# Domain products as sixteen 32x32 tiles per group in place of four 128x128 products with zero blocks

## The diff under test

`dW` keeps only the sixteen 32x32 matrices of a group, stacked four to a partition quarter, and its zeros are no longer written or waited for. The bias product becomes four, one for each quarter of output rows, and the four 128x128 products become sixteen 32x32 ones, on the diagonal tiles of the array.

```diff
-        dW = sb("dW", [NP, B // Q, Q, A])
+        dW = sb("dW", [NP, B // Q, A])
...
                 if w == 6:
                     sp.wait_ge(s["zeros_done"], 1)
                     ld(sp, eobd[:, :, :, :, :].rearrange("p g h q o -> p (g h q o)"), zeros[:, :], "eobd_zero")
-                    ld(sp, dW[:, :, :, :].rearrange("p (c h) q o -> p c (h q o)", h=H),
-                       zeros[:, :].rearrange("p (c n) -> p c n", c=1).broadcast_to([NP, NQ, TQ]), "dW_zero")
...
                 if w == 16:
                     sp.wait_ge(s["dwd_done"], 16)
-                    sp.wait_ge(s["dW_zero"], 16)
                 if 16 <= w < 16 + Q:
                     q = w - 16
-                    ld(sp, dW[A * q:A * q + A, :, q, :],
+                    ld(sp, dW[A * q:A * q + A, :, :],
                        dw_dram.rearrange("(h q) (a o) -> q a h o", q=Q, a=A)[q], "dW_done")
...
-                mm(bk[1][:, 0:H * S], brow3[:, i, :], in_group[:, :, :].rearrange("k g s -> k (g s)"), start=True, stop=False)
+                for q in range(Q):
+                    rows = slice(A * q, A * q + A)
+                    mm(bk[1][rows, 0:H * S], brow3[:, i, rows], in_group[:, :, :].rearrange("k g s -> k (g s)"), start=True,
+                       stop=False)
                 for h in range(H):
-                    last = mm(bk[1][:, h * S:(h + 1) * S], dW[:, H * i + h, :, :].rearrange("p q o -> p (q o)"),
-                              hid[:, i % 2, h * S:(h + 1) * S], start=False, stop=(h == H - 1))
+                    for q in range(Q):
+                        rows = slice(A * q, A * q + A)
+                        last = mm(bk[1][rows, h * S:(h + 1) * S], dW[rows, H * i + h, :],
+                                  hid[rows, i % 2, h * S:(h + 1) * S], start=False, stop=(h == H - 1))
                 last.then_inc(s["eo_mm"], 1)
```

More of the change, by code:

```diff
@@ L160, in cond_seq_program @@
             sorted_done
-            dG_done dwd_done dW_zero dW_done bias_mm bias_done bpd_done brow3_done in_group_done eobd_done eobd_zero zeros_done down_done hid_done
+            dG_done dwd_done dW_done bias_mm bias_done bpd_done brow3_done in_group_done eobd_done eobd_zero zeros_done down_done hid_done
             eo_mm up_done bst2_done mv2_done ve2_done rstd2_done nmean2_done
```

## The program it belongs to

```python
# layer 1: rotation of feature pairs; layer 2: expert MLP 128 -> 512 -> 128, residual, layer norm
# layer 3, per sample b, A = 32, D = 128
hidden = gelu(einsum('bsd,ad->bsa', x, down_W) + down_b)
Wsel = expert_W[domain_id]                      # one 32x32 matrix for each sample
hidden = einsum('bsa,boa->bso', hidden, Wsel) + expert_b[domain_id] + domain_emb[domain_id]
x = layernorm(einsum('bsa,da->bsd', hidden, up_W) + up_b + x) * ln_gamma + ln_beta
# layer 4: x + strength(x) * (x @ M + bias), with M from two orthogonalised 128x32 matrices
```

## Baseline

| what | value |
|---|---|
| median time | 171.51 us |
| profiled execution, its own time / its span | 170.61 / 168.6 us |
| TensorE (PE) busy | 148.9 us, 88% |
| VectorE / ScalarE / GpSimd busy | 111.7 / 108.6 / 107.7 us |
| granted clock of TensorE, mean | 0.953 |
| transfer of the zeros of `dW` | 2048.0 KB, 10.4 us to landing |
| four transfers of the blocks of `dW` | 128.0 KB each |
| eight L859 records at full clock (chain, from 25.93 us) | 0.95 us |
| eight L973 records (chain, from 130.69 us) | 0.87 us |
| eight L959 records (chain, from 131.56 us) | 0.36 us |
| GpSimd's `rstd2` (L318) of groups 0, 1, 2, 3 starts at | 120.89, 124.12, 128.22, 132.10 us |
| GpSimd's `rstd2` (L318) of groups 4, 5, 6, 7 starts at | 137.30, 142.51, 147.72, 152.91 us |
| TensorE's `up` (first L987) of groups 0, 1, 2, 3, 4 starts at | 118.08, 121.47, 124.94, 128.37, 133.16 us |

### One profiled run, no edit

How to read it: one execution, slowest core, us unless ns; L and a number is a source line. 1 busy time by engine, 2 the same in 40 slices (tenths; PEclk the granted TensorE clock), 3 DMA queues, 4 the chain that set the end, 5 groups by cost and what they waited for, 6 DMA issues and landing times.

```text
span 168.6 us, 4339 instructions
## 1 busy us (share of the span) xinstructions
PE 148.9 (88%) x1217; PEld 138.3 (82%) x1217; DVE 111.7 (66%) x523; ACT 108.6 (64%) x333; POOL 107.7 (64%) x208
## 2 busy tenths in 40 slices
PE   6778799986999999999999999998999999962850
PEld 2467699976999999999999999986898999962850
DVE  0667757691788787878798887532348578693650
ACT  3045456852778888787888767655699889855310
POOL 5144127972677878797877772322259999999962
PEclk9999999997899999999999999999999999999555
DMA  4999236997383996454454443000000010111131
GB/s 101 380 378 377 95 107 196 307 298 288 88 291 124 226 203 193 130 147 136 116 166 128 124 123 77 6 0 4 0 0 4 2 63 28 41 62 62 62 120 67
DMA packets 14008, 22.43 MB, mean 133 GB/s; under 512 B 5865, under 2 KB 6306, under 8 KB 13858
## 3 DMA queue, kind: packets, MB, share of 16 engines
q1 hardware_dynamic: 11932, 16.39, 32.0%
q0 software_dynamic: 1584, 5.24, 9.1%
q10 hardware_dynamic: 470, 0.53, 1.1%
HBM read 17.16 MB, written 2.65 MB: 117 GB/s over the span
## 4 chain that ended last, share of the span: by engine, by line
PE 69%; DMA 10%; POOL 7%; DVE 5%; issue 3%; ACT 3%; POOLq 1%; ACTq 0%; SPq 0%
PE bank L841 20%; PE bank L859 20%; DMA wi<-in_l_w 7%; PE bank L987 4%; PE bank L973 4%; DMA xg<-in_x,gi 3%; PE bank L868 3%; PE bank L829 3%; POOL out L336 2%; PE bank L854 2%; POOL x2k L331 2%; PE bank L779 2%; PE bank L997 2%; PE bank L1021 2%; POOL x2k L329 1%
## 5 line engine op out<-in xcount | busy, mean ns | idle before, releaser
L434 ACT ACTIVATE hT<-bank,vecW 128x128 f32<-128x128 f32 x152 | 43.7, 371 | 5.4 <-PE bank L841 4.9
L841 PE MATMUL bank<-xT,wi 128*128 128x128 f32 x304 | 42.8, 286 | 2.9 <-DMA wi<-in_l_w 2.2
L859 PE MATMUL bank<-wo,hT 128*128 x304 | 43.1, 286 | 0.0
L841 PEld LDWEIGHTS bank<-xT,wi 128*128 128x128 f32 x304 | 39.3, 202 | 3.5 <-DMA wi<-in_l_w 2.3
L859 PEld LDWEIGHTS bank<-wo,hT 128*128 128x128 f32 x304 | 37.8, 195 | 0.5
L282 POOL TENSOR_TENSOR gsv<-Zp,phalf 64x1 f32<-64x1 f32 x32 | 22.9, 715 | 23.4 <-DVE Zp L649 23.2
L417 ACT ACTIVATE x1T<-bank,vecW 128x128 f32 x38 | 17.5, 460 | 14.9 <-PE bank L868 14.8
L294 POOL TENSOR_TENSOR rstd<-ve,mhalf 128x1 f32<-128x1 f32 x38 | 21.0, 553 | 3.2
L645 DVE BATCH_NORM_STATS2 bst<-bank 128x6 f32<-128x128 f32 x38 | 10.9, 288 | 11.4 <-PE bank L859 11.3
L614 DVE SCALAR_TENSOR_TENSOR xr<-xg,tr,xr 128x128 f32<-128x128 f32 x40 | 16.4, 422 | 0.6 <-ACT xr L377 0.6
L661 DVE TENSOR_SCALAR y<-bank,mv,rstd 128x128 f32<-128x128 f32 x38 | 15.1, 397 | 0.6 <-POOL rstd L294 0.6
(11 more groups left out here) (209 smaller groups left out, 296.8 us busy)
## 6 DMA issues: line engine op xcount, KB each, us to landing
wi<-in_l_w SPq DMA_DIRECT2D x38, 256.0 KB, 3.0
wo<-in_l_w SPq DMA_DIRECT2D x1, 2048.0 KB, 10.2
dW<-zeros SPq DMA_DIRECT2D x1, 2048.0 KB, 10.4
prm<-in_params SPq DMA_DIRECT2D x1, 852.5 KB, 5.7
dw_by_batch<-dG SPq DMA_DIRECT2D x1, 512.0 KB, 3.9
dW<-dw_by_batch SPq DMA_DIRECT2D x4, 128.0 KB
eobd<-zeros SPq DMA_DIRECT2D x1, 256.0 KB, 3.0
cst<-in_const_f ACTq DMA_DIRECT2D x1, 193.5 KB, 5.8
```

The costliest lines, as they stand in the source:

```text
L434: act.activation(hT[:, w % 2, c * NP:(c + 1) * NP], half(w, c), ACT.Gelu, bias=vecW[:, c, w:w + 1]).then_inc(s["gelu_done"], 1)
L841: last = mm(half(w, c), wi[:, w % NWI, c * D:(c + 1) * D], xT[:, w, :], start=True, stop=True)
L859: last = mm(OT[w % 3][:, 0:NP], hT[:, w % 2, c * NP:(c + 1) * NP], wo[:, bass.ds(e, 1), c * D:(c + 1) * D].rearrange("p o d -> p (o d)"), ...
```

## A guess before measuring

The prediction took TensorE as full up to 115 us and GpSimd as nearly saturated from layer 3's third group on. It summed 171.5 - 3.9 + 1.35 = 168.9 us and predicted 168.8 us, range 166.8 to 171.8.

## Measured

The kernel now needs 2.7% less time.

The kernel after takes 165.99 us (median of four runs, 165.54 to 167.02), against 171.49 us before (four runs): a ratio of 0.9726, 95% interval 0.9663 to 0.9789. The profiled executions took 170.61 us before and 165.54 us after. The ratios here are taken over the fast runs of both kernels, without those over 1.5% above the fastest, and are not the quotients of the medians, which would be 0.968 here.

What follows compares the result with a forecast made beforehand.

Steps and rivals of the forecast that it cites:

- The wait and what follows it: Window after the zeros of dW: removing them wins back 2.15 us of TensorE waiting plus 0.86 + 0.5 + 0.4, together 3.9 us.
- the place in the queue: Weight transfer issued right behind the 2 MB of zeros took 11.47 us, usually 3.0; without them it lands long before needed.
- The cost of the products: expert() in layer 3, eight times: 1.4 us per group with the bias instead of 0.96, so 0.45 us more each.
- The time of one record on one tile: In expert(): 32x32 records on one tile follow each other every 0.06 us, which would make 1.9 us per group.
- The overlap of tiles: In expert(): records in turn on four column tiles take 0.045 us each, 1.4 us per group; fully concurrent, under 0.9.
- How much of TensorE's time reaches the end: Layer 3: GpSimd nearly saturated from the third group on, so only the first three delays count, 3 x 0.45 = 1.35 us.
- The way to slower: In expert(): 32x32 records strictly one after another, 0.1 us each, 3.4 us per group, kernel about 184 us; chance of slower 0.08.

## Looking back

### Why the prediction was right in its direction and wrong in its size

The main cause of the gain is the transfer of 2 MB of zeros that the change drops. It stood in SyncE's queue ahead of weights of layer 2, the expert MLP, and TensorE ran dry behind it: it waited 2.15 us, and 4.21 of the 4.80 us that the trace of the kernel after has won at the last store were won before layer 3 begins. With this transfer alone put back into the changed kernel, into a tile that nothing reads, it took 170.37 us, 1.001 times the kernel before, where the changed kernel takes 0.9726 times as long. With the old wide products kept and the zeros cut into eight transfers of 256 KB between the weights, it took 0.9812 times as long. The 32x32 products are worth 0.6 us at the last store by the traces.

**The wait and what follows it: right in its two terms.** The prediction put 3.9 us on the removed zeros: 2.15 us of waiting for weights and some 1.8 us at half clock behind it. In the trace of the changed kernel, layer 3 begins 4.21 us earlier. Of this, 2.76 us are there when the window that had waited begins, at 36.70 instead of 39.46 us. The other 1.45 us come from the stretch from there to layer 3, which took 73.80 instead of 75.25 us. In the kernel before it began at half clock: eight records of the second matrix product took 1.81 us instead of 0.95, and work that takes 3.00 us in the changed kernel took 4.75. So the half clock cost 1.75 us at first, as forecast, and 0.30 were regained before layer 3. Against that, 0.45 of the 2.76 us were lost before the wait began (36.98 against 36.53 us for the product ahead of it), which the prediction did not have; 0.3 of it is a pause of TensorE near 32 us. That these two nearly cancel is luck. The half clock behind the wait is read from the two traces only. In the profile of the run with the zeros put back the clock stayed at 1.00 behind a wait of 1.41 us, so a wait for these weights does not always bring the drop.

**That it is the place in the queue: right.** The prediction held that the weights were late because they were issued right behind the zeros. Issued from ScalarE's queue at about the same time, the same 2 MB still took 10.1 us, but the four weight transfers issued beside and behind it landed in 6.6 us in the median instead of 10.0, TensorE did not wait for them, and the kernel took 167.48 us, 0.9781 times the kernel before. The Trainium skill says in DMA: Bandwidth & Descriptors, Queues, rings and completion order, that each DMA engine takes turns between the queues for which it has work; the trace agrees, with 6.6 against 10.0 us.

**The cost of the products: wrong, and this is the step that failed.** The prediction took 1.4 us per group for the sixteen 32x32 products and the bias (`expert` in the program of TensorE), 0.45 more than before, and so 3 x 0.45 = 1.35 us more at the end. They took 0.56 us per group: 0.17 for the bias, for which the sum had no term of its own, and 0.38 for the 32 records of the products, 0.012 us each. So `expert` became 0.4 us shorter, and 0.6 us were won at the last store where 1.35 were to be lost. That is 1.9 of the 2.8 us between the forecast 168.8 and the measured 166.0 us; 0.3 more lie before layer 3 (4.21 against 3.9), and the rest is in none of these stretches. Two sizes were wrong:
- The time of one record on one tile. I took 0.06 us from earlier small products, with 32 moving columns too, that add two matrices of 18 rows into one tile. The reading is right, but it does not carry over, and why was not tried. With the products ordered tile by tile, eight records of each tile in a row, 32 records took 0.83 us, or 0.026 us each. The Trainium skill, TensorEngine Tiling (Array Packing), Instruction Overhead, gives about 60 cycles for each matmul; at 2.4 GHz an estimate from this page is 0.025 us, and this run agrees with 0.026. The 0.012 us of the next point lie below it.
- The overlap of tiles. In the order of the change consecutive products lie on four diagonal tiles, and the same 32 records took 0.38 us, 2.2 times faster. I had scaled another product instead, the one that computes the hidden values of layer 3 (`down`), eight records in 0.36 us, but its records carry 128 moving columns and these carry 32: its time per record says little about theirs. The Trainium skill describes this overlap in TensorE: Matmul & The Clock Gate, Part 3: Packing small matmuls, for tiles with rows of their own.

**How much of TensorE's time reaches the end: nearly right.** The prediction held that GpSimd is saturated from the third group on, and that only the first three groups count. It was the first two. The marks are the beginning of layer 3, GpSimd's step on the layer norm of the third group (the third `rstd2`), and the last store. From the third `rstd2` to the last store it took 36.57 us before, 36.75 after, and 36.76 with the products left out altogether. From the beginning of layer 3 to the third `rstd2` it took 13.51, 12.74 and 12.15 us. The saving of TensorE over eight groups was 8 x 0.38 = 3.0 us; 0.77 us of it were won in the first of these stretches, and 0.59 us were left at the last store.

**The way to slower**, small products strictly one after another at 0.1 us a record, did not occur. Even when ordered so that tiles follow each other instead of overlapping, they cost as much as the wide products did (0.83 against 0.87 us), and the kernel took 166.22 us.

### What to carry to other kernels

A large fill in the queue that also brings the weights costs what it delays, not its bytes: look in the chain for a transfer several times longer than its usual landing, and for what was issued ahead of it; cutting the fill into pieces or moving it to another queue gets most of the gain without touching the arithmetic. To cost small products, forecast a range: a record with 32 moving columns on one tile took 0.06 us in one stage of this kernel and 0.026 in another. Count separately how many distinct tiles are in flight, and issue them so that neighbours lie on different tiles. Then ask which engine is saturated behind the stage, since the savings beyond that point stay inside it.

### What the runs showed that I had not expected

- A float32 product of a 32x32 tile with 32 moving columns costs 2 x 0.012 us when four diagonal tiles alternate and 2 x 0.026 us when one tile is used four times in a row. Four 128x128 products with the same 32 moving columns cost 8 x 0.109 = 0.87 us. So leaving out the zero blocks more than halves the time in the first order (0.38 us) and gains next to nothing in the second (0.83 us).
- A slow start hides in a later wait. The run with the zeros put back had a granted clock of 0.50 until about 25 us and reached its wait for weights 1.29 us later than the kernel before. Its weights landed only 0.55 us later, so it waited 1.41 us instead of 2.15. The wait in one trace is therefore not the price of the transfer.
- In the three profiles that have the 2 MB transfer TensorE pauses once for 0.3 to 0.6 us near 32 to 34 us and waits for nothing that the profile shows (0.62 us in the run with ScalarE's queue). The kernel after and the run with small pieces have no such pause. What it is was not tried.
